# Attention's divisors as eight extra columns of its output products

## The edit

The divisor products of heads 0 to 6 are gone. The eight vectors z stand as eight more columns beside the first half of mo (high and low parts, written once), and the output of a tile is two groups of three passes, of 264 and 256 columns, into two neighbouring banks; VectorE takes the head's own one of the eight columns, adds epsilon, inverts it and scales both halves with it. Two such pairs of banks alternate (4 and 5, 6 and 7). So q moves to three banks (0 to 2) in rotation, mo to bank 3 (4 for the first head), and ScalarE reads q in halves. VectorE forms s in two halves, ahead of tiles 2 and 4. The last head keeps the old form: one group of three passes of 512 columns per tile, and eight divisor products.

```diff
+        ZC = HALF // 2
+        mo_h = sb("mo_h", [P, 2, 2, ZC + AH], F32R)
+        mo_l = sb("mo_l", [P, 2, 2, ZC + AH], F32R)
...
+        def q_bank(i, hf):
+            return 2 * i + hf if i < 2 else (2 * (i - 2) + hf) % 3
+
+        def mo_bank(h):
+            return 4 if h == 0 else 3
+
+        def out_bank(h, t):
+
+            return 6 + t % 2 if h == AH - 1 else 4 + 2 * (t % 2)
...
+                for slot in range(2):
+                    nc.scalar.activation(mo_h[:, slot, 0, ZC:], z_sb[:], ACT.Copy).then_inc(z_hi, 1)
                 for h in range(AH):
...
-                    nc.scalar.activation(expq[:], q, ACT.Relu, bias=bq_neg[:, h:h + 1],
-                                         scale=-1.0).then_inc(act_chain, 1)
+                    for hf in range(2):
+                        last = nc.scalar.activation(expq[:, hf * HALF:(hf + 1) * HALF], bank[:, q_bank(h, hf), :],
+                                                    ACT.Relu, bias=bq_neg[:, h:h + 1], scale=-1.0)
+                    last.then_inc(act_chain, 1)
                     act.wait_ge(act_chain, h + 1)
                     nc.scalar.activation(expq[:], expq[:], ACT.Exp, scale=-1.0)
-                    nc.scalar.activation(reluq[:], q, ACT.Relu, bias=bq_sb[:, h:h + 1]).then_inc(q_read, 1)
+                    for hf in range(2):
+                        last = nc.scalar.activation(reluq[:, hf * HALF:(hf + 1) * HALF], bank[:, q_bank(h, hf), :],
+                                                    ACT.Relu, bias=bq_sb[:, h:h + 1])
+                    last.then_inc(q_read, 1)
...
-                def form_s(h):
+                def form_s(h, hf):
                     dve.wait_ge(q_read, h + 1)
                     if h >= 2:
                         dve.wait_ge(sl_ready, h - 1)
-                        dve.wait_ge(den_done, h - 1)
-
-                    nc.vector.tensor_tensor(s[:, h % 2, :], expq[:], reluq[:], ALU.add).then_inc(s_ready, 1)
+
+                    cols = slice(hf * HALF, (hf + 1) * HALF)
+                    ins = nc.vector.tensor_tensor(s[:, h % 2, cols], expq[:, cols], reluq[:, cols], ALU.add)
+                    ins.then_inc(s_ready if hf == 1 else s_halves, 1)
 
                 def add_out(h, t):
                     dve.wait_ge(out_done, h * NT + t + 1)
-                    nc.vector.scalar_tensor_tensor(
-                        out=x[:, t, :], in0=bank[:, 6 + t % 2, :], scalar=rden[:, h % 2, t:t + 1],
-                        in1=x[:, t, :], op0=ALU.mult, op1=ALU.add).then_inc(added, 1)
-
+                    first, den = out_bank(h, t), rden[:, h % 2, t:t + 1]
+                    if h == AH - 1:
+                        nc.vector.scalar_tensor_tensor(
+                            out=x[:, t, :], in0=bank[:, first, :], scalar=den,
+                            in1=x[:, t, :], op0=ALU.mult, op1=ALU.add).then_inc(added, 1)
+                    else:
+                        link(nc.vector.tensor_scalar(den, bank[:, first, ZC + h:ZC + h + 1], DEN_EPS, None, ALU.add))
+                        link(nc.vector.reciprocal(den, den))
+                        halves = x[:, t, :].rearrange("p (a c) -> p a c", a=2)
+                        nc.vector.scalar_tensor_tensor(
+                            out=halves, in0=bank[:, first:first + 2, 0:ZC], scalar=den,
+                            in1=halves, op0=ALU.mult, op1=ALU.add).then_inc(added, 1)
...
-                        if t == 2 and i <= AH:
-                            form_s(i - 1)
+                        if t in (2, 4) and i <= AH:
+                            form_s(i - 1, t // 4)
...
-                        dve.wait_ge(den_done, h + 1)
-                        if h >= 2:
-                            dve.wait_ge(added, (h - 1) * NT)
-                        first = (h % 2) * NT
-                        link(nc.vector.tensor_scalar(rden[:, h % 2, :], bank[:, 5, first:first + NT], DEN_EPS, None,
-                                                     ALU.add))
-                        link(nc.vector.reciprocal(rden[:, h % 2, :], rden[:, h % 2, :]))
+                        if h == AH - 1:
+                            dve.wait_ge(den_done, 1)
+                            link(nc.vector.tensor_scalar(rden[:, h % 2, :], bank[:, 5, 0:NT], DEN_EPS, None, ALU.add))
+                            link(nc.vector.reciprocal(rden[:, h % 2, :], rden[:, h % 2, :]))
...
+                def out(h, t):
+                    slot, tok, first = h % 2, slice(t * P, (t + 1) * P), out_bank(h, t)
+                    high, low = sh[:, slot, tok], sl[:, slot, tok]
+                    if h == AH - 1:
+                        last = three_pass(nc, bank[:, first, :], high, low, mo_h[:, slot, :, 0:ZC],
+                                          mo_l[:, slot, :, 0:ZC], True, True)
+                    else:
+                        three_pass(nc, bank[:, first, 0:ZC + AH], high, low, mo_h[:, slot, 0, :], mo_l[:, slot, 0, :],
+                                   True, True)
+                        last = three_pass(nc, bank[:, first + 1, 0:ZC], high, low, mo_h[:, slot, 1, 0:ZC],
+                                          mo_l[:, slot, 1, 0:ZC], True, True)
+                    last.then_inc(out_done, 1)
...
                     for t in range(NT):
+                        if 3 <= i < AH and t == KT:
+                            pe.wait_ge(q_read, i)
...
                         if i >= 2:
                             h = i - 2
-                            if h * NT + t >= 2:
+                            if h == AH - 1:
+                                pe.wait_ge(added, h * NT + max(t - 1, 0))
+                            elif h * NT + t >= 2:
                                 pe.wait_ge(added, h * NT + t - 1)
-                            tok = slice(t * P, (t + 1) * P)
-                            three_pass(nc, bank[:, 6 + t % 2, :], sh[:, h % 2, tok], sl[:, h % 2, tok],
-                                       mo_h[:, h % 2, :], mo_l[:, h % 2, :], True, True).then_inc(out_done, 1)
+                            out(h, t)
...
-                        pe.wait_ge(s_ready, h + 1)
-                        for t in range(NT):
-                            col = (h % 2) * NT + t
-                            last = nc.tensor.matmul(bank[:, 5, col:col + 1], s[:, h % 2, t * P:(t + 1) * P],
-                                                    z_sb[:, h:h + 1], start=True, stop=True)
-                        last.then_inc(den_done, 1)
+                        if h == AH - 1:
+                            pe.wait_ge(s_ready, h + 1)
+                            pe.wait_ge(added, (AH - 1) * NT)
+                            for t in range(NT):
+                                last = nc.tensor.matmul(bank[:, 5, t:t + 1], s[:, h % 2, t * P:(t + 1) * P],
+                                                        z_sb[:, h:h + 1], start=True, stop=True)
+                            last.then_inc(den_done, 1)
```

More of the change, by code:

```diff
@@ L233, in attention_block @@
         wo_sum = sb("wo_sum", [P, 2, DIM])
-        mo_h = sb("mo_h", [P, 2, DIM], F32R)
-        mo_l = sb("mo_l", [P, 2, DIM], F32R)
+        ZC = HALF // 2
+        mo_h = sb("mo_h", [P, 2, 2, ZC + AH], F32R)
+        mo_l = sb("mo_l", [P, 2, 2, ZC + AH], F32R)
+        eps = sb("eps", [P, 1])
         expq = sb("expq", [P, TOKENS])
@@ L250, in attention_block @@
         bias_ready = sem("bias_ready")
+        z_hi = sem("z_hi")
+        z_ready = sem("z_ready")
         wq_hi = sem("wq_hi")
@@ L264, in attention_block @@
         chain = sem("chain")
+        s_halves = sem("s_halves")
         act_chain = sem("act_chain")
         pool_chain = sem("pool_chain")
+        def q_bank(i, hf):
[4 more added lines that the diff above has]
+            return 6 + t % 2 if h == AH - 1 else 4 + 2 * (t % 2)
         with nc.Block() as block:
@@ L360, in _ @@
                         act.wait_ge(s_ready, h)
-                    q = bank[:, 2 * (h % 2):2 * (h % 2) + 2, :].rearrange("p a c -> p (a c)")
-                    nc.scalar.activation(expq[:], q, ACT.Relu, bias=bq_neg[:, h:h + 1],
-                                         scale=-1.0).then_inc(act_chain, 1)
+                    for hf in range(2):
+                        last = nc.scalar.activation(expq[:, hf * HALF:(hf + 1) * HALF], bank[:, q_bank(h, hf), :],
+                                                    ACT.Relu, bias=bq_neg[:, h:h + 1], scale=-1.0)
+                    last.then_inc(act_chain, 1)
                     act.wait_ge(act_chain, h + 1)
                     nc.scalar.activation(expq[:], expq[:], ACT.Exp, scale=-1.0)
-                    nc.scalar.activation(reluq[:], q, ACT.Relu, bias=bq_sb[:, h:h + 1]).then_inc(q_read, 1)
+                    for hf in range(2):
+                        last = nc.scalar.activation(reluq[:, hf * HALF:(hf + 1) * HALF], bank[:, q_bank(h, hf), :],
+                                                    ACT.Relu, bias=bq_sb[:, h:h + 1])
+                    last.then_inc(q_read, 1)
```

(57 more changed lines are left out.)

## The computation

```python
q = (hidden_states @ Wq.T + bq).reshape(b, s, H, D)
sig_q = jax.nn.elu(q) + 1.0
q_sel = sig_q[:, :, ::G, :]
num = jnp.einsum('bshd,hde->bshe', q_sel, M)
den = jnp.einsum('bshd,hd->bsh', q_sel, z)[..., None] + EPS
retrieved = num / den
out_heads = jnp.repeat(retrieved, G, axis=2)
output = out_heads.reshape(b, s, H * D) @ Wo.T
```

## Where the time went without the edit

| what | value |
|---|---|
| time, median of 3 runs (lowest to highest) | 1736.9 us (1736.45 to 1739.39) |
| profiled execution: its own time, span | 1737.69 us, 1735.9 us |
| busy over the span: TensorE, VectorE, ScalarE, GpSimd | 97%, 69%, 73%, 42% |
| TensorE, 94.14 to 107.85 us (turn 6), 107.85 to 121.56 us (turn 7) | 13.71 us busy of 13.71, each |
| VectorE in the same two turns | 8.33 and 8.11 us busy |
| turn 8, 121.56 to 131.75 us: TensorE, VectorE | 9.03 and 7.81 us busy of 10.19 |
| granted clock of TensorE in these three stretches | 1.00 |
| TensorE idle ahead of the first divisor product (34.05 us) | 2.25 us |
| granted clock of TensorE, 27 to 34 us, 34 to 42 us | 1.00, 0.57 |
| divisor's addition of epsilon (L460), mean; s (L434), mean | 167 ns; 1330 ns |
| one divisor group (L524), 8 products as 16 passes, two per product | 1.84 us |
| query products and output products, start to start of a 512-column pass | 0.23 us |

### One profiled run, no edit

How to read it: one execution, slowest core, us unless ns; L and a number is a source line. 1 busy time by engine, 2 the same in 40 slices (tenths; PEclk the granted TensorE clock), 3 DMA queues, 4 the chain that set the end, 5 groups by cost and what they waited for, 6 DMA issues and landing times.

```text
span 1735.9 us, 26827 instructions
## 1 busy us (share of the span) xinstructions
PE 1684.0 (97%) x9484; PEld 1378.6 (79%) x9484; DVE 1190.5 (69%) x1846; ACT 1269.4 (73%) x2171; POOL 732.2 (42%) x792
## 2 busy tenths in 40 slices
PE   6998799999999999999999999999999999999999
PEld 5876577888888888888888888888888888888877
DVE  5665676767676767667776767676767676767785
ACT  4333148987888779877987798778887889688851
POOL 3553122544344334443444444434443444344470
PEclk9998799999999999999999999999999999999999
DMA  4320225423232323332333232323232233223311
GB/s 170 109 68 1 75 65 159 122 93 105 86 112 85 117 74 111 95 109 83 113 93 107 78 110 88 116 88 109 94 110 78 86 115 104 90 79 115 105 70 49
DMA packets 98564, 166.46 MB, mean 96 GB/s; under 512 B 11616, under 2 KB 49888, under 8 KB 96768
## 3 DMA queue, kind: packets, MB, share of 16 engines
q1 hardware_dynamic: 98432, 164.75, 29.7%
HBM read 158.43 MB, written 6.29 MB: 95 GB/s over the span
## 4 chain that ended last, share of the span: by engine, by line
PE 81%; DVE 4%; ACT 2%; issue 1%; DVEq 0%; ACTq 0%
PE bank L203 15%; PE bank L205 15%; PE bank L204 15%; PE bank L1837 7%; PE bank L1865 7%; PE bank L1866 7%; PE bank L1869 7%; PE bank L1854 4%; PE bank L1827 3%; PE bank L1916 1%; DVE m_xc L1558 1%; DVE m_gate L1558 0%; PE bank L1845 0%; ACT m_mt L1321 0%; DVE m_xc L1492 0%
## 5 line engine op out<-in xcount | busy, mean ns | idle before, releaser
L203 PE MATMUL bank<-xh,w_h 128*128 128x512 f32 x1152 | 463.3, 402 | 3.4 <-DVE m_xc L1558 2.9
L205 PE MATMUL bank<-xh,w_l 128*128 128x512 f32 x1152 | 451.8, 392 | 0.0
L204 PE MATMUL bank<-xl,w_h 128*128 128x512 f32 x1152 | 449.4, 390 | 0.0
L1236 POOL TENSOR_TENSOR m_z_l<-m_zg,m_z_h 128x512 fp32r<-128x512 f32 x128 | 177.6, 1387 | 568.6 <-ACT m_z_h L1397 568.6
L1321 ACT ACTIVATE m_mt<-m_mt,m_unit 128x128 f32<-128x128 f32 x1024 | 312.1, 390 | 0.0
L1215 POOL TENSOR_TENSOR w_l<-w_raw,w_h 128x512 fp32r<-128x512 f32 x144 | 187.7, 1303 | 230.9 <-ACT w_h L1288 230.9
L1569 DVE TENSOR_TENSOR x<-x,bank 128x512 f32<-128x512 f32 x128 | 87.8, 686 | 264.5 <-PE bank L1869 264.5
L203 PEld LDWEIGHTS bank<-xh,w_h 128*128 128x128 f32 x1152 | 216.8, 188 | 55.7 <-issue 13.6
L205 PEld LDWEIGHTS bank<-xh,w_l 128*128 128x128 f32 x1152 | 216.5, 188 | 47.3
L1558 DVE SCALAR_TENSOR_TENSOR m_xc<-bank,m_par_conv,m_xc 128x1020 f32<-128x1020 f32 (+2 forms) x192 | 244.6, 1274 | 10.4 <-ACT m_xc L1300 5.4
L204 PEld LDWEIGHTS bank<-xl,w_h 128*128 128x128 f32 x1152 | 217.1, 188 | 41.7
(11 more groups left out here) (275 smaller groups left out, 2781.0 us busy)
## 6 DMA issues: line engine op xcount, KB each, us to landing
m_mt<-ncs_rows SPq DMA_DIRECT2D x128, 512.0 KB, 3.7
w_raw<-w_in SPq DMA_DIRECT2D x144, 256.0 KB, 3.0
m_wo_raw<-w_out_in SPq DMA_DIRECT2D x64, 256.0 KB, 5.1
m_e<-ecs_rows SPq DMA_DIRECT2D x128, 128.0 KB, 3.5
a_wo_raw<-wo_in SPq DMA_DIRECT2D x8, 1024.0 KB, 4.9
x<-x_in SPq DMA_DIRECT2D x8, 256.0 KB, 4.6
a_wq_raw<-wq_in SPq DMA_DIRECT2D x8, 256.0 KB, 4.1
x_saved<-x SPq DMA_DIRECT2D x1, 2048.0 KB, 9.1
```

The costliest lines, as they stand in the source:

```text
L203: nc.tensor.matmul(out, ah, bh, start=first, stop=False)
L204: nc.tensor.matmul(out, ah, bl, start=False, stop=False)
L205: return nc.tensor.matmul(out, al, bh, start=False, stop=last)
L1236: nc.gpsimd.tensor_tensor(z_l[:, s % 2, :, :], zg[:], f(z_h[:, s % 2, :, :]), ALU.subtract).then_inc(zl_ready, 1)
```

## A guess before measuring

TensorE was taken to bound attention, with mo's chain beside the divisor products between heads. 1.4 + 0.6 + 3.6 + 0.8 - 0.7 = 5.7 us more gave 1742.5 us, range 1738.5 to 1749.

## Measured

New time over old: 1.0051, so slower.

The changed kernel takes 1746.1 us (median of 5 runs, 1744.6 to 1748.8) against 1737.4 us for the kernel before (now five runs): 1.0051 times the time before, with a 95% interval from 1.0036 to 1.0065. The profiled execution has a span of 1743.8 us against 1735.9 us.

The account below looks back on a forecast made before the run.

Parts of the forecast that it names:

- What the removed products were worth: Between two heads: 1.84 us of divisor products stand beside mo's chain, TensorE idles there instead; 0.1 us per gap, 0.7 us saved.
- What the middle turns pay: Six middle heads: two narrow passes cost 0.03 us more per token tile, 1.4 us; late banks 0.1 us per head, 0.6 us.
- The turn without query products: Eighth stretch of attention: VectorE sets the pace at 1.2 us per tile, 13.9 us against 10.2, 3.6 us more.
- The first head: First head of attention: split reads of q and s, and a longer idle stretch at the low clock, add 0.8 us.
- Behind attention: After attention: nothing absorbs the 5.7 us added.
- The strongest way to a faster kernel: Between heads: divisor products, not mo's chain, set six gaps of about 1.7 us; about 1732 us; chance of faster 0.09.
- The fear on the slow side: Between heads: new idle gaps of 1.6 us might lower the granted clock; six times 1.6 us more, about 1752 us.

## Looking back

### Why the prediction was right, and where it missed

The forecast was slower, 1742.5 us against 1736.9, and the time came out at 1746.1 against 1737.4 us: the direction and the range held, the size was 5.6 us of 8.7.

The main cause of the loss is that the removed work paid for nothing. TensorE's loop goes in turns, in each of which it works on three heads at once and ends by forming mo, the matrix that gives a head's output. With 1.84 us of divisor products gone from the end of a turn, TensorE waited up to 1.62 us there for mo's low part, so all that the change added made the kernel longer: in the two profiled executions 2.45 us in turns 1 and 2, 1.42 us in turns 3 to 7, 2.46 us in turns 8 and 9, which have no query products, and 1.64 us in the last store, together with the small rest 7.9 us.

**What the removed products were worth.** The step was that the divisor products stand beside another chain between two heads, mo's high part on ScalarE (0.60 us) and its low part on VectorE (0.69 us), and that taking them away turns their time into idle time. This held. In the changed kernel TensorE waits up to 1.62 us for the low part ahead of each middle turn, 8.1 us in five turns. With seven of eight divisor products taken from six heads of the kernel before, the time was 1.0004 of it (0.9994 to 1.0013). With mo's chain alone taken out of the gap, it was 1.0008 (0.9998 to 1.0018). With both gone a middle turn fell from about 14.0 to 12.47 us.

**What the middle turns pay.** The step was 0.03 us more per token tile for two narrow passes in place of one, and about 0.1 us per head for banks that come free late, less 0.1 us for each gap between turns: net about 1.3 us in six turns. Turns 3 to 7 became 1.42 us longer, 0.21 to 0.39 us each. That is near the sum, but by luck, as its terms missed both ways. TensorE waited for no bank in these turns, and their tiles took 1.05 us more in all (11.27 to 11.45 us per turn against 11.14), where the terms for tiles and banks give 1.7. The gap, from the start of mo's product to the next turn's first pass, was not 0.1 us shorter: it grew from 2.56 to 2.64 us, since that pass started 0.26 us behind the end of the low part and not 0.18. Why it did is open.

**The turn without query products.** The step was that VectorE's two new instructions per tile set the pace of turn 8. They do: with a constant in place of the divisor the turn, taken from one low part of mo to the next, fell from 11.94 to 9.96 us, below the 10.19 us before. The size was off. I put 1.2 us per tile and 13.9 us for the turn, first pass to first pass (3.7 us more than 10.2, where my sum took 3.6); a tile costs 1.05 us and the turn took 12.7, 2.5 us more than before. On such instructions the page "VectorE: DVE Perf Modes" of the Trainium skill, section "The TRN2 errata — SBUF-src ops pay a fixed extra latency per instruction", says that an instruction with its source in SBUF pays a fixed cost, so that many small tiles pay it each. The trace agrees: a reciprocal of one column per tile takes 164 ns, of eight columns 203 ns.

**The first head.** The step allowed 0.8 us for split reads and a longer stretch at the low clock. Turns 1 and 2 together cost 2.45 us. About 1.1 us of it is s formed in two halves: GpSimd's subtraction of 1.26 us began between them, and the second half took 1.76 us instead of 0.69. This is read from the traces, in which all four kernels with the halves show it and none of the other four; no run moved GpSimd's work alone. By estimate some 0.9 us more went into a stretch of turn 2 at the lower clock (0.50, 1.2 GHz) of 5.3 us in place of 3.5. With the first head's divisor products put back the low stretch was no shorter, so its cause is open.

**Behind attention.** The step was that nothing there absorbs the loss. That is so (the way from the end of attention to the last addition differs by 0.3 us), but I did not ask whether something is added there: the last store took 3.7 us instead of 2.0, 1.6 us of the time, with an instruction transfer (a packet of the DMA queue that the profile names so) among its packets. The kernel before with a TensorE stream longer by 115 instructions showed the same in its trace, and a changed kernel whose stream was longer still, so that the transfer came sooner, did not. This term was not in the sum. Of the 7.9 us between the profiled executions the sum has 5.7: it lacks these 1.6 us and as much in the first head (2.45 against 0.8), and it has 1.1 us too much for the turns without query products. So the time's place in the range owes something to misses that offset each other.

The strongest way to a faster kernel, that the divisor products set the gaps, is ruled out: with seven of eight removed from six heads the time did not move. The fear on the slow side, that the new gaps of 1.6 us lower the granted clock, did not come true: it read 1.00 in turns 6 to 8.

### What to carry to other kernels

Before removing work from the busiest engine, look for a chain on other engines that ends at the same point: the work is worth only the time by which it outlasts that chain, here under 0.1 us of 1.8 (with seven of eight products removed a turn went from 13.71 to 13.67 us), and a busy share of 100%, which TensorE had in these turns, can't show it. When the removed work comes back in small pieces on another engine, find the stage in which that engine has no slack (here the turn without query products) and price it there by the distance of two starts. If a gain is wanted from such a change, move the second chain out of the gap in the same step: here that took 1.5 us from every middle turn. It made up for most of the loss and no more: the kernel then took 1.0010 times the time before (1.0001 to 1.0019).

### What was not expected of the hardware

With an instruction transfer of about 0.02 MB among its packets the last store took 3.6 to 4.2 us, in four of eight kernels, and 2.0 us without one, in the other four. The length of TensorE's stream decided which: the kernel before with nothing but a longer stream had it, and the changed kernel with a stream longer still had not. So some 1.6 us of a span can come from the number of instructions alone; how the transfer delays the store, the traces do not show.

With s cut into two VectorE instructions, each with two inputs in SBUF, GpSimd's instruction of 1.26 us started 0.05 us ahead of the second, which then took 1.76 us for 512 columns that otherwise take 0.69. The Trainium skill, "Trainium Architecture — The Big Picture", section "What this means for kernel authors", states that the two engines' shared port pair is an exclusive lock and not a split of bandwidth. The trace agrees: in the kernel before it was GpSimd that took longer, 1.79 us, while VectorE's piece of 1024 columns held its 1.23 us.
